# A packed super-token sum, a low part in two pieces, and affinity scaling on GpSimd

## The edit

- The super-token sum (SFT) is done by grid rows. Each of seven rows has four tiles (an odd tile in the middle is used by two rows) and 27 weight columns, held 32 wide. Four rows lie side by side in the columns of the array: piece 0 has rows 0 to 3, piece 1 rows 4 to 6. VectorE copies both pieces to SBUF, and two matmuls with a constant matrix (FLD) fold the rows into the 81 super-token places.
- The affinities of images 1 to 3 are scaled by GpSimd in slot 2 (image 1) or slot 1, where VectorE did it after slot 1.
- The low part is written, and multiplied, in two pieces: chunks 0 and 1 of the hidden dimension, then chunk 2.
- Slot 3 of images 1 and 2 puts its addition ahead of the next low part.
- The split of the second layer's weights comes after the normalising of image 0's super tokens, the scaled copy w2_f after its projection. The last gate logits' step moves by a slot, and the fillers (FILL) of image 0 are set anew.

```diff
+LOW_CHUNKS = ((0, 2), (2, 3))
...
-    return b + 1 < B and (11 <= slot < (18 if b + 2 < B else SLOTS - 2) or b > 0 and slot in (1, 2))
+    return b + 1 < B and (11 <= slot < (18 if b + 2 < B else SLOTS - 2) or b > 0 and slot in (1, 2, 3))
...
-        EARLY = {(3, 1): (1, "SFT", 0, 0, 4), (4, 0): (1, "SFT", 0, 1, 4), (4, 1): (1, "SFT", 0, 2, 4),
-                 (5, 0): (1, "SFT", 0, 3, 4), (5, 1): (1, "SUPT", 0), (6, 0): (1, "QKV", 0), (6, 1): (1, "SCO", 0),
+        EARLY = {(3, 1): (1, "SFT", 0), (4, 1): (1, "SFT", 1), (5, 0): (1, "FLD", 0), (5, 1): (1, "SUPT", 0), (6, 0): (1, "QKV", 0), (6, 1): (1, "SCO", 0),
...
@@ gpsimd
+            def affinities_scaled(b):
+                pool.wait_ge(S["scale_ready"], 2 * b + 2)
+                pool.wait_ge(S["side_done"], number[(b - 1, "SFT", 1)] + 1)
+                scale_affinities(pool, 0, PAIRS, ps1.link).then_inc(S["affr_ready"], 2)
...
                     if b + 1 < B:
+                        if slot == (2 if b == 0 else 1):
+                            affinities_scaled(b + 1)
                         if slot == 3:
                             affinity_weights(b + 1)
...
@@ scalar
             affinities_high(0)
-            scale_weights()
             super_turned(0)
...
             act.activation(scrap[:, 5:6], scrap[:, 0:1], ACT.Gelu)
+            scale_weights()
...
@@ vector
+            def super_partial(b, k):
+                bank = opened((b, "SFT", k))
+                rows = ZONE * len(super_rows(k))
+                dve.tensor_copy(parts_sb[0:rows, k, :], bank[0:rows, 0:XC]).then_inc(S["side_dve"], 1)
...
-                dve.tensor_tensor(hl[:, i % 2, :, 0:n], h32[:, i % 3, :, 0:n], hh[:, i % 3, :, 0:n], ALU.subtract
-                                  ).then_inc(S["hl_ready"], 1)
+                for c0, c1 in LOW_CHUNKS:
+                    dve.tensor_tensor(hl[:, i % 2, c0:c1, 0:n], h32[:, i % 3, c0:c1, 0:n], hh[:, i % 3, c0:c1, 0:n],
+                                      ALU.subtract).then_inc(S["hl_ready"], 1)
...
             affinities_scaled_first(1)
+            super_partial(0, 0)
             first_weights(1)
-            split_weights()
+            split_second_bias()
+            super_partial(0, 1)
             super_normalised(0)
+            split_second_weights()
...
-                    affinities_scaled(1)
...
-                    if slot == 1:
-                        affinities_scaled(b + 1)
...
@@ tensor
-                    ins = pe.matmul(place(v)[0:NP, 0:XC], super_weight(t)[0:n, :], xt[0:n, b, t, :], start=(t == 0),
-                                    stop=(t == T - 1), skip_group_check=True)
...
+            def sum_super(b, k):
+                o = bank((b, "SFT", k))
+                pe.wait_ge(S["affr_ready"], 2 * b + k + 1)
+                for j in range(ROW_PARTS):
+                    for r in super_rows(k):
+                        g = r % 4 * ZONE
+                        ins = pe.matmul(o[g:g + ZONE, 0:XC], affr[:, r * ROW_PARTS + j, :], xt[:, b, super_tile(r, j), :],
+                                        start=(j == 0), stop=(j == ROW_PARTS - 1), skip_group_check=True)
+                ins.then_inc(S["side_done"], 1)
+
+            def fold_super(b):
+                pe.wait_ge(S["side_dve"], reads_up_to((b, "SFT", 1)))
...
+                for k in range(2):
+                    rows = ZONE * len(super_rows(k))
+                    ins = pe.matmul(o[0:NP, 0:XC], fold_sb[0:rows, k, :], parts_sb[0:rows, k, :], start=(k == 0),
+                                    stop=(k == 1))
+                ins.then_inc(S["side_done"], 1)
...
-                pe.wait_ge(S["hl_ready"], halved(i))
-                for j, (n, e) in enumerate(parts):
-                    for c in range(CH):
...
+                for m, (c0, c1) in enumerate(LOW_CHUNKS):
+                    pe.wait_ge(S["hl_ready"], low_pieces(i) - len(LOW_CHUNKS) + m + 1)
+                    for j, (n, e) in enumerate(parts):
+                        for c in range(c0, c1):
```

More of the change, by code:

```diff
@@ L60 @@
 LOGIT_COPIES = 4
+ROW_PARTS = 4
 NORMAL = {3: 3, 4: 4, 8: 5, 10: 6}
@@ L129, in halved, with low_pieces @@
     return sum(not whole(k) for k in range(i + 1))
+def low_pieces(i):
+    return len(LOW_CHUNKS) * halved(i)
 def constants():
@@ L147, in constants @@
     near = np.tile(np.concatenate([near, np.zeros((G, E))], axis=1), (1, G))
+    fold = np.zeros((128, 2, NP))
+    for r in range(G):
+        for k in range(K9):
+            fold[r % 4 * ZONE + k, r // 4, (r + k // GP) * GP + k % GP] = 1.0
     spread = np.zeros((128, NP))
@@ L152, in constants, with build @@
     return (table.astype(np.float32), row.astype(np.float32), cells.astype(np.float32), near.astype(np.float32),
-            spread.astype(np.float32))
-def build(nc, x, xtok, table, inner, cells, near, spread, wqkv, wproj, bproj, projx, gate_w, gate_b, w1, b1, w2, b2, out):
+            spread.astype(np.float32), fold.reshape(128, 2 * NP).astype(np.float32))
+def build(nc, x, xtok, table, inner, cells, near, spread, fold, wqkv, wproj, bproj, projx, gate_w, gate_b, w1, b1, w2, b2, out):
     with ExitStack() as ctx:
@@ L206, in build @@
         spread_sb = sb("spread_sb", [128, NP])
-        affr = sb("affr", [PT, PAIRS * (TR * NP + 2 * GP)])
+        affr = sb("affr", [PT, PAIRS * ROW_PARTS * 2, ZONE])
+        parts_sb = sb("parts_sb", [128, 2, XC])
+        fold_sb = sb("fold_sb", [128, 2, NP])
         st2 = sb("st2", [PT, T, 6])
@@ L254, in build, with super_rows, super_tile @@
         hl = sb("hl", [128, 2, CH, UT], F16)
-        def super_weight(t):
-            return affr[:, t * NP:(t + 1) * NP]
+        def super_rows(k):
+            return range(4 * k, min(G, 4 * k + 4))
+        def super_tile(r, j):
+            return r * TR // 2 + j
         def cell_weight(t):
@@ L270, in set_cell_weights, with scale_affinities @@
                     [PT, last, 4, 2]), onehot.unsqueeze(1).unsqueeze(1).to_broadcast([PT, last, 4, 2]), ALU.mult)
-        def scale_affinities(engine, k0, k1):
-            wide = affr[:].rearrange("p (k q) -> p k q", k=PAIRS)[:, :, 0:TR * NP].rearrange("p k (j n) -> p k j n", j=TR)
+        def scale_affinities(engine, k0, k1, link=None):
+            wide = affr[:, :, 0:K9].rearrange("p (k s) n -> p k s n", k=PAIRS)
             narrow = aff[:].rearrange("p (k j) n -> p k j n", k=PAIRS)
@@ L277, in scale_affinities @@
             lower = min(k1, PAIRS - 1)
-            for p0, p1, last, j0, j1, at in ((0, PT, k1, 0, 3, 0), (0, PT, lower, 4, TR, GP), (0, CELL, k1, 3, 4, 0),
-                                             (CELL, PT, lower, 3, 4, GP)):
-                ins = engine.tensor_tensor(wide[p0:p1, k0:last, j0:j1, at:at + K9], narrow[p0:p1, k0:last, j0:j1, :],
+            for p0, p1, last, j0, j1, at in ((0, PT, k1, 0, 3, 0), (0, PT, lower, 4, TR, 5), (0, CELL, k1, 3, 4, 3),
+                                             (CELL, PT, lower, 3, 4, 4)):
+                ins = engine.tensor_tensor(wide[p0:p1, k0:last, at:at + j1 - j0, :], narrow[p0:p1, k0:last, j0:j1, :],
                                            scale[p0:p1, k0:last, j0:j1].unsqueeze(3).to_broadcast(
                                                [p1 - p0, last - k0, j1 - j0, K9]), ALU.mult)
+                if link is not None and p0 == 0:
+                    link(ins)
             return ins
@@ L292, in build @@
         names = """
-            tab_in spread_in small_in gatew_in weights_in w1_in near_in cells_in xa_in0 xa_in1 xa_in2 xa_in3
+            tab_in spread_in fold_in small_in gatew_in weights_in w1_in near_in cells_in xa_in0 xa_in1 xa_in2 xa_in3
             xb_in0 xb_in1 xb_in2 xb_in3
@@ L307, in build @@
         IDLE = 2
-        READER = {"SF": "act", "CEN": "act", "LOG": "dve", "SFT": "dve", "AFT": "act", "SUPT": "act", "QKV": "dve",
+        READER = {"SF": "act", "CEN": "act", "LOG": "dve", "SFT": "dve", "FLD": "dve", "AFT": "act", "SUPT": "act", "QKV": "dve",
                   "SCO": "dve", "PRT": "act", "HEA": "dve", "HET": "act", "PRO": "dve", "PIX": "dve"}
@@ L313, in build @@
         first = ([(0, "SF", 0), (0, "CEN", 0)] + [(0, "LOG", k) for k in range(4)]
-                 + [(0, "SFT", 0), (0, "SUPT", 0), (0, "AFT", 0), (0, "QKV", 0), (0, "AFT", 1), (0, "SCO", 0),
+                 + [(0, "SFT", 0), (0, "SFT", 1), (0, "FLD", 0), (0, "SUPT", 0), (0, "AFT", 0), (0, "QKV", 0), (0, "AFT", 1), (0, "SCO", 0),
                     (0, "AFT", 2), (0, "PRT", 0), (0, "HEA", 0), (0, "HET", 0), (0, "AFT", 3), (0, "PRO", 0),
@@ L361, in build @@
         FILL = {(0, "CEN", 0): 4, (0, "LOG", 0): 1, (0, "LOG", 1): 1, (0, "LOG", 2): 1, (0, "LOG", 3): 9,
-                (0, "SFT", 0): 5, (0, "AFT", 0): 1, (0, "AFT", 1): 1, (0, "PRT", 0): 5, (0, "HET", 0): 1, (0, "PRO", 1): 6, (0, "PIX", 3): 2, (1, "SF", 0): 3,
```

(67 more changed lines are left out.)

## The computation

```python
def _stoken_forward(xs, qkv_w, proj_w, proj_b):
    ...
    sf = xg.mean(axis=(3, 5))                        # 7x7 cells of 64 pixels
    sf9 = unfold3(sf)...                             # the 3x3 cells around each
    aff = softmax(einsum('bnpc,bnck->bnpk', pix, sf9) * scale)
    aff_sum = fold3(aff.sum(2)...)
    sft = fold3(einsum('bnpc,bnpk->bnck', pix, aff)...)
    sft = sft / (aff_sum + 1e-12)                    # the super-token sum, normalised
    ...                                              # attention over the 49, projection
    return einsum('bnck,bnpk->bncp', unfold3(out), aff)
...
x = x + _stoken_forward(_ln_c(x), ...)
t = t + experts(_ln_t(t))                            # gelu(x w1 + b1) w2 + b2, two of four, weighted
```

## Baseline

| what | value |
|---|---|
| time, median of 3 (lowest, highest) | 465.17 us (463.86, 465.2) |
| time of the profiled execution | 465.72 us |
| its span in the profile | 463.9 us |
| TensorE busy with matmuls (PE) | 451.5 us, 97% |
| VectorE (DVE) | 406.2 us, 88% |
| ScalarE (ACT) | 339.4 us, 73% |
| GpSimd (POOL) | 159.2 us, 34% |
| granted TensorE clock, mean | 0.999 |

### Profiler output for the unedited kernel

One profiled execution on the slowest core, in us unless ns is written; L12 is line 12 of the kernel. 1 busy time (PEld: TensorE's weight loads), 2 busy tenths in 40 slices (PEclk: granted clock), 3 DMA queues, 4 the chain that ended last, 5 costly groups with the idle time before them and its releaser, 6 DMA issues.

```text
span 463.9 us, 14033 instructions
## 1 busy us (share of the span) xinstructions
PE 451.5 (97%) x5742; PEld 317.3 (68%) x5742; DVE 406.2 (88%) x1095; ACT 339.4 (73%) x315; POOL 159.2 (34%) x300
## 2 busy tenths in 40 slices
PE   9889999999999999999999999999999999999996
PEld 5666757766668876777667876776666666666665
DVE  7687888889999989978998889978999888998886
ACT  1046248787977678687977868778978787999983
POOL 4082147530541873131450832130460840112100
PEclk9999999999999999999999999999999999999999
DMA  8739108071300246052200241044200222342100
GB/s 239 237 130 281 33 16 165 19 132 28 61 19 3 52 54 142 18 100 60 61 19 3 54 53 37 18 75 84 45 22 15 55 53 37 44 61 52 28 18 21
DMA packets 65468, 30.67 MB, mean 66 GB/s; under 512 B 63374, under 2 KB 63510, under 8 KB 65013
## 3 DMA queue, kind: packets, MB, share of 16 engines
q1 hardware_dynamic: 64290, 27.49, 28.3%
q10 hardware_dynamic: 1114, 2.29, 1.6%
HBM read 12.37 MB, written 4.82 MB: 37 GB/s over the span
## 4 chain that ended last, share of the span: by engine, by line
PE 68%; DVE 17%; issue 4%; ACT 4%; DMA 3%; POOL 3%; SPq 1%; DVEq 0%; POOLq 0%; ACTq 0%
PE ps L1460 21%; PE ps L1490 17%; PE ps L1495 8%; PE ps L1466 5%; PE ps L1482 4%; DMA xt<-xtok 3%; DVE xt L1139 3%; PE ps L1318 3%; DVE hl L1123 3%; ACT h L794 2%; PE ps L1303 2%; PE ps L1398 2%; PE ps L1443 1%; DVE xs L1034 1%; ACT hh L802 1%
## 5 line engine op out<-in xcount | busy, mean ns | idle before, releaser
L794 ACT ACTIVATE h<-ps 128x1536 f32<-128x1536 f32 (+1 forms) x100 | 142.3, 1424 | 58.3 <-PE ps L1466 57.9
L1123 DVE TENSOR_TENSOR hl<-h,hh 128x1536 f16<-128x1536 f32 (+1 forms) x91 | 161.7, 1781 | 7.1 <-issue 6.9
L802 ACT CAST hh<-h 128x1536 f16<-128x1536 f32 (+1 forms) x91 | 133.3, 1465 | 2.9
L1139 DVE SCALAR_TENSOR_TENSOR xt<-ps,gl,xt 128x96 f32<-128x96 f32 (+1 forms) x400 | 99.7, 310 | 21.3 <-PE ps L1495 16.2
L567 POOL TENSOR_TENSOR x<-xs,x 128x384 f16<-128x384 f32 (+1 forms) x28 | 35.7, 1275 | 213.0 <-ACT x L759 213.0
L1490 PE MATMUL ps<-w_hi,hh 128*128 128x96 f16 x1092 | 104.5, 207 | 0.0
L1490 PE MATMUL ps<-w_lo,hh 128*128 128x96 f16 x1092 | 103.8, 206 | 0.0
L1490 PEld LDWEIGHTS ps<-w_hi,hh 128*128 128x128 f16 x1092 | 92.7, 98 | 10.9 <-issue 7.2
L1490 PEld LDWEIGHTS ps<-w_lo,hh 128*128 128x128 f16 x1092 | 94.1, 98 | 0.0
L1460 PE MATMUL ps<-xhl,w_b 128*128 128x512 f16 (+1 forms) x336 | 84.4, 353 | 0.0
L1460 PE MATMUL ps<-xhl,w_a 128*128 128x512 f16 (+1 forms) x336 | 84.2, 353 | 0.0
(11 more groups left out here) (172 smaller groups left out, 524.8 us busy)
## 6 DMA issues: line engine op xcount, KB each, us to landing
xch<-x SPq DMA_DIRECT2D x4, 1176.0 KB, 9.7
out<-xt SPq DMA_DIRECT2D x24, 192.0 KB, 2.5
xt<-xtok SPq DMA_DIRECT2D x4, 663.0 KB, 9.7
xt<-xtok SPq DMA_DIRECT2D x4, 612.0 KB, 8.0
h<-w ACTq DMA_DIRECT2D x2, 570.0 KB
h<-w ACTq DMA_DIRECT2D x1, 576.0 KB
xhl<-x SPq DMA_TRANSPOSE x28, 3.7
wqkv_sb<-wqkv ACTq DMA_DIRECT2D x1, 228.0 KB
```

The source lines that it names most:

```text
L794: act.activation(h32[:, i % 3, :, 0:width(i)], z, ACT.Gelu, scale=1.0 / WS).then_inc(S["h_ready"], 1)
L802: act.copy(hh[:, i % 3, :, 0:width(i)], h32[:, i % 3, :, 0:width(i)]).then_inc(S["hh_ready"], 1)
L1123: dve.tensor_tensor(hl[:, i % 2, :, 0:n], h32[:, i % 3, :, 0:n], hh[:, i % 3, :, 0:n], ALU.subtract).then_inc(S["hl_ready"], 1)
L1139: ins = dve.scalar_tensor_tensor(out=xt[0:n, b, t, 0:C], in0=ps[0:n, sum_bank(i), j * C:(j + 1) * C], scalar=gl[0:n, b % 2, t, e:e + 1], i ...
```

## On the chip

The kernel now needs 1.1% more time.

The changed kernel takes 470.44 us (median) against 465.19 us of the kernel before beside it: a ratio of 1.0113, 95% interval 1.0086 to 1.0141. It is slower by about 5 us, where 461.0 us was forecast. One of its four executions fell in a slower state (479.18 us, mean granted clock 0.966); the others took 469.45, 469.55 and 471.34 us, so the loss is some 4 to 6 us. The profiled execution is the one of 471.34 us; its span is 469.5 us.

What follows compares the result with a forecast made beforehand. TensorE's work was taken to set the time, VectorE close behind, unless the change makes TensorE wait. Sum: 465.2 - 5 (images 2 and 3) + 2.3 (image 1) - 1.5 (low part) = 461.0 us, range 457 to 466.

Steps and rivals of the forecast that it cites:

- The wait for GpSimd at image 1: Scaling of image 1's affinities, queued on GpSimd behind image 2's deviation, ready near 85.3 us: TensorE stands about 5.5 us.
- the wait less the shorter matmuls: Super-token sum of image 1: TensorE stands about 5.5 us and gets 3.2 back, so 2.3 us lost.
- 3.2 us back from the shorter sum of image 1: Super-token sum on TensorE: 5.4 us becomes about 1.6 plus 0.5 for fold and copies, 3.2 us less per image.
- The low part in two pieces: Low matmuls: two pieces take some 1.5 us of the 2.6 us for which weight loads waited on the low part.
- VectorE's more and shorter instructions: Slots 1 to 8: VectorE becomes the limit, images 2 and 3 give 1 us only, image 1 stands 7: 467 us.
- The gain of 2.5 us each at images 2 and 3: Super-token sums of images 2 and 3: 2.5 us won of each 3.2, 5 us together.
- Ahead of the experts: Before the experts start: no gain, as the affinities' turn on GpSimd's part sets the pace there.

## Afterwards

### Why the prediction was wrong

The main cause of the slower time is one wait: GpSimd took up the scaling of image 1's affinities only behind the deviation of image 2, and TensorE stood 5.7 us for it at 81.6 us. The deviation is a chain of small statistics steps. With the scaling, and the weights that follow it, moved ahead of the deviation in GpSimd's program the kernel took 464.31 us in place of 470.44 (469.45 to 471.34 in three of its four executions). The second cause is the low part in two pieces: with it whole again and the wait left in, the kernel took 466.56 us; with both undone, 460.63 us, which is 4.7 us under the 465.29 us of the kernel before beside it.

Point by point:

- The wait for GpSimd at image 1 was foreseen, with its cause and its length: 5.5 us were forecast (the forecast's own two times, 85.3 less 79.6 us, make 5.7), and 5.7 us were measured. The length came out so well in part by luck: GpSimd got to the scaling 3.2 us after TensorE asked and not 3.9 us as reckoned, but then took 2.5 us and not 1.8. What the wait costs was wrong. The forecast took the wait less the shorter matmuls, +2.3 us; the slots with the sum of image 1 lost 5.35 us. In the 5.1 us after the idle time TensorE was granted 0.50 of its clock: the second layer's 24 matmuls of that slot with the first float16 part of the gelu took 2.03 us and not the 1.02 of the kernel before, the 12 with the low part 0.96 and not 0.51, the first piece of the super-token sum 1.59 us and not the 0.91 of the kernel with the scaling moved ahead. These three alone are 2.1 us. The forecast priced idle time at its own length.
- The same step counted 3.2 us back from the shorter sum of image 1. Without the wait they weren't to be had: with the scaling moved ahead these slots won 0.23 us only, as VectorE's low parts took 4.85 us beside GpSimd's work in place of 3.79, and TensorE waited 1.91 us for the addition behind them.
- The low part in two pieces was to take some 1.5 us of the 2.6 us for which weight loads waited on it. That term had the wrong sign. The waits did go (0.5 us are left), but VectorE pays. An undisturbed pair takes 1.82 us, one whole 1.75 to 1.76 us; in slots 13 to 17 of images 0 to 2 each slot is 0.07 us longer, and part of that comes back behind them. Where GpSimd subtracts for the next tokens at the same time it gets in between the pieces, and the pair takes 2.55 us. VectorE's addition then comes later, and TensorE's weight loads wait for it: 10.2 us in all and not 5.1. Together this cost some 3 us: with the low part whole the kernel took 466.56 us, the low-part waits were 3.3 us and those for the addition 3.3 us. The forecast counted only the consumer's wait and not the producer's time; it named VectorE's more and shorter instructions as the way to a slower end, and placed them in slots 1 to 8 only.
- The gain of 2.5 us each at images 2 and 3 was too high: they brought 1.78 and 1.49 us. The sum is shorter by 3.0 us (5.4 us to 1.8 and 0.6), where 3.2 was reckoned (its terms, 5.4 less 1.6 and 0.5, make 3.3). But TensorE then waits 1.4 to 1.5 us for VectorE at each of these sums, where the kernel before had no such wait: 0.7 us for the copy of the second piece, 0.4 us for the normalised super tokens, and 0.3 to 0.4 us for an addition. VectorE works without a gap there, from 195.7 to 204.7 us at image 2, on low parts, normalising and the super tokens. With both causes undone these slots win only 1.9 and 1.6 us.
- Ahead of the experts nothing was expected: the profiled execution lost 1.96 us there, with the granted clock at 0.51 from 44.6 to 48.1 us; of four other kernels with the same work up to that point, one profiled execution was late by 2.0 us as well, and three were between 0.4 us earlier and 0.3 us later than the kernel before. The cause stays open.
- Not seen at all was a gain: the gate logits of the last image, moved by a slot, freed an addition for which TensorE had waited 1.08 us; slots 23 and 24 of image 2 gained 1.3 us. This is read from the two traces and wasn't tried by itself.

From the start to the end of the profiled execution, the stages' lags, +1.96 + 5.35 + 0.53 - 1.78 + 0.83 - 1.49 + 0.05 - 1.27 + 1.44, make the 5.62 us by which the span grew. A range up to 466 us left out that the half clock and the pieces could come on top of the wait.

### What to carry to other kernels

Work moved to an idle engine is worth what its place in that engine's program allows: look up what the engine does at that moment, not its busy share (GpSimd had 34%), and put the new work ahead of what nobody waits for yet. A wait of TensorE is to be priced with what follows it, here 5.7 us of wait and over 2 us at half clock behind it; and what taking it out wins depends on which engine holds TensorE up next: here VectorE did, and 5.6 us were won in these slots. To hand a tile over in pieces didn't pay here, where the producer had no time to spare: against the same kernel with the low part whole, the pieces took 2.8 us off one kind of wait of the weight loads, put 6.9 us on another, and let GpSimd's instruction in between.

### What the hardware showed that was not expected

- GpSimd's small steps, one after another with a semaphore between them, cost about 0.3 us each (128x25 elements), but the last four of them took 3.9 us beside VectorE's low parts; the deviation of image 2 held GpSimd from 74.1 to 84.9 us. The scaling behind it took 2.3 us for 756 elements in a partition; VectorE takes 1.3 us for it.
- On VectorE, a split of a 1536-column subtraction into 1024 and 512 costs 0.07 us if nothing interferes, and 0.8 us if GpSimd comes between. The page VectorE: DVE Perf Modes of the Trainium skill (section "The TRN2 errata — SBUF-src ops pay a fixed extra latency per instruction") says that many small tiles pay a fixed latency each, where one large tile pays it once. The trace agrees in kind: the pieces last 1.22 and 0.68 us by themselves, against 1.75 us whole; back to back they overlap, and 0.07 us is what is left.
- With the same work up to that point, two profiled executions had TensorE at half clock (0.51 and 0.53 from 44.6 to 48.1 us) and three had it at 1.00.
